# Attention products in float32r parts on two row tiles instead of stacked bf16 parts

**Profiler page.** The page is one execution under the profiler, slowest core; times in us unless marked ns, Lnnn a source line. Parts: engine busy times, 40 slices in busy tenths (PEclk is TensorE's granted clock), DMA queues, the critical chain, the costliest instruction groups (busy, mean ns, idle before and its releaser), DMA issues.

```text
span 2382.0 us, 42467 instructions
## 1 busy us (share of the span) xinstructions
PE 2104.8 (88%) x13100; PEld 1093.9 (46%) x13100; DVE 1657.8 (70%) x3195; ACT 1159.9 (49%) x1423; POOL 503.7 (21%) x495
## 2 busy tenths in 40 slices
PE   7668999999999969998899999999999699888881
PEld 3212333333333258885233333333332499877781
DVE  7666787887888056555977777777781566688882
ACT  5304665665666822223066656656668321344440
POOL 1710101000010015553100000000000205255445
PEclk9757999999999979998599999999999789999995
DMA  4661000000000080001100000000000402311113
GB/s 147 161 108 69 15 8 15 8 15 8 8 15 1 7 104 26 19 0 47 31 11 8 15 9 8 15 8 8 15 1 2 161 1 72 129 44 48 44 37 113
DMA packets 80840, 93.00 MB, mean 39 GB/s; under 512 B 11934, under 2 KB 69158, under 8 KB 80550
## 3 DMA queue, kind: packets, MB, share of 16 engines
q1 hardware_dynamic: 77608, 82.47, 13.3%
q0 software_dynamic: 3072, 8.39, 1.1%
HBM read 66.89 MB, written 29.57 MB: 40 GB/s over the span
## 4 chain that ended last, share of the span: by engine, by line
PE 61%; issue 15%; DVE 12%; POOL 6%; DMA 2%; SPq 2%; ACT 1%; DVEq 0%; POOLq 0%; ACTq 0%
PE ps L640 17%; PE ps L680 14%; PE ps L617 14%; PE ps L772 4%; DVE M L1444 4%; PE ps L773 3%; PE ps L774 3%; DVE VHH L1642 3%; POOL HL L1249 3%; DVE MXC L1405 2%; SPq L428 2%; PE ps L609 1%; DMA KSTK<-k_parts 1%; DVE VHF L1637 1%; POOL YG L1298 1%
## 5 line engine op out<-in xcount | busy, mean ns | idle before, releaser
L1405 DVE TENSOR_REDUCE MXC<-ps 128x1 f32<-128x400 f32 (+1 forms) x1792 | 904.7, 565 | 238.1 <-PE ps L617 213.3
L978 ACT ACTIVATE PR<-ps 128x1024 f32<-128x1024 f32 (+1 forms) x832 | 815.1, 1021 | 450.8 <-PE ps L680 447.6
L617 PE MATMUL ps<-KSTK,QST 96*128 96x400 bf16 (+1 forms) x1792 | 517.0, 347 | 22.2 <-DVE MXC L1405 16.4
L680 PE MATMUL ps<-QST,KSTK 99*128 99x512 bf16 (+1 forms) x1664 | 509.6, 392 | 25.7 <-issue 13.2
L640 PE MATMUL ps<-PR,VG 128*32 128x512 f32 (+1 forms) x3328 | 460.5, 626 | 1.2 <-ACT PR L978 1.2
L617 PEld LDWEIGHTS ps<-KSTK,QST 96*128 96x128 bf16 x1792 | 153.3, 100 | 566.5 <-DVE MXC L1405 481.8
L680 PEld LDWEIGHTS ps<-QST,KSTK 99*128 99x128 bf16 (+1 forms) x1664 | 160.3, 101 | 160.4 <-issue 48.0
L1183 POOL COPY VG<-V 128x768 f32 (+1 forms) x64 | 32.0, 529 | 893.3 <-PE ps L640 893.3
L772 PE MATMUL ps<-VXH,VWH 128*128 128x256 f32 x624 | 177.9, 285 | 9.3 <-DVE VHF L1637 5.0
L773 PE MATMUL ps<-VXL,VWH 128*128 128x256 f32 x624 | 178.3, 286 | 0.0
L774 PE MATMUL ps<-VXH,VWL 128*128 128x256 f32 x624 | 177.8, 285 | 0.0
(11 more groups left out here) (190 smaller groups left out, 2644.8 us busy)
## 6 DMA issues: line engine op xcount, KB each, us to landing
QST<-q_parts SPq DMA_DIRECT2D x192, 64.0 KB, 2.2
RES<-in_w SPq DMA_DIRECT2D x24, 512.0 KB, 9.8
q_parts<-PARTS SPq DMA_DIRECT2D x16, 384.0 KB, 3.0
x_by_slot<-in_zeros SPq DMA_DIRECT2D x1, 5888.0 KB, 93.6
XROWS<-x_by_slot SPq DMA_DIRECT2D x23, 256.0 KB, 2.7
y_by_slot<-YROWS SPq DMA_DIRECT2D x23, 256.0 KB, 2.1
k_parts<-PARTS SPq DMA_DIRECT2D x16, 300.8 KB, 3.3
KSTK<-k_parts SPq DMA_DIRECT2D x6, 800.5 KB
```

What stands on the lines that cost most here:

```text
L617: last = nc.tensor.matmul(ps[:, bank, 0:w], QST[0:NSTACK, bass.ds(head, 1), 128 * qt:128 * qt + 128].rearrange("p a b -> p (a b)"), KSTK[0 ...
L680: last = nc.tensor.matmul(ps[0:KROWS[j], score_bank(tail, j, half) + h % 2, :], KSTK[:, bass.ds(head, 1), 128 * j:128 * j + KROWS[j]].rear ...
L978: nc.scalar.activation(PR[p_slot(u, j, half)][0:rows, :, :], ps[0:rows, bank:bank + 2, :], ACT.Exp, scale=DH ** -0.5).then_inc(exp_done, 1)
L1405: nc.vector.reduce_max(MXC[:, pair, ch:ch + 1], ps[:, bank, 0:MAXCOLS[ch][1]], AX.X).then_inc(row_taken, 1)
```

**Old kernel.**

| What | Value |
| --- | --- |
| Median of 3 runs | 2391.97 us (2389.15 to 2397.58) |
| Span of the profiled execution | 2382.0 us |
| TensorE products busy | 2104.8 us (88%) |
| TensorE weight loads busy | 1093.9 us (46%) |
| VectorE busy | 1657.8 us (70%) |
| ScalarE busy | 1159.9 us (49%) |
| GpSimd busy | 503.7 us (21%) |
| Maxima reductions on VectorE (1,792) | 904.7 us |
| Exponentials on ScalarE (832) | 815.1 us |
| Chain that ended last | TensorE 61%, issue 15%, VectorE 12%, GpSimd 6% |

**Task.**

```python
q = (query @ Wq.T).reshape(B, Nq, h, dh).transpose(0, 2, 1, 3)
k = (key @ Wk.T).reshape(B, Nk, h, dh).transpose(0, 2, 1, 3)
v = (value @ Wv.T).reshape(B, Nk, h, dh).transpose(0, 2, 1, 3)
q = _rope(q, qpos)          # layer 0 only
k = _rope(k, kpos)
scores = jnp.einsum('bhqd,bhkd->bhqk', q, k) / jnp.sqrt(jnp.float32(dh))
attn = jax.nn.softmax(scores, axis=-1)
x = jnp.einsum('bhqk,bhkd->bhqd', attn, v)
...
x = x + attention_0(layernorm(x), ctx);  x = x + experts_0(layernorm(x))
x = x + attention_1(layernorm(x), ctx);  x = x + experts_1(layernorm(x))
```

**Modification.** q and k are cut into two float32r parts, and three products of parts are stacked: 48 rows and two for the maximum. Even heads lie in rows 0 to 49, odd heads in rows 64 to 113. The maxima pieces come in pairs of one even and one odd head, and a half of a step has one even and one odd head. The split of q and k has one ScalarE and one GpSimd operation for each piece instead of two of each; the ones are copied to KSTK from a row that VectorE sets, and the split waits for that.

```diff
-MAXCOLS = [(0, 401), (401, 400), (801, 400), (1201, 400)]
-WIDE_STEP, WIDE = 400, 401
-PRODUCTS = [(0, 0), (0, 1), (0, 2), (1, 0), (1, 1), (2, 0)]
+MAXCOLS = [(0, 400), (400, 400), (800, 400), (1199, 402)]
+WIDE = 402
+PRODUCTS = [(0, 0), (0, 1), (1, 0)]
 NSTACK = 16 * len(PRODUCTS)
+ROWS_APART = 64
...
-    KSTK = keep.take("KSTK", [NSTACK + 3, H, S], bf16)
+    KSTK = keep.take("KSTK", [128, H // 2, S], f32r)
...
-    QST = r.take("QST", [NSTACK + 3, H, QB], bf16)
+    QST = r.take("QST", [128, H // 2, QB], f32r)
...
+        def maxima_of(c):
+
+            odd, rest = c % 2, c // 2
+            return (odd, *divmod(rest, len(MAXCOLS)))
...
                 for p, (_, part) in enumerate(PRODUCTS):
-                    sp.dma_start(KSTK[16 * p:16 * p + 16, h0:h1, :],
-                                 kd[l][part].rearrange("(d h) n -> d h n", h=H)[:, h0:h1, 0:S]).then_inc(loaded, 16)
+                    for odd in range(2):
+                        row = ROWS_APART * odd + 16 * p
+                        src = kd[l][part].rearrange("(d h two) n -> d two h n", h=H // 2, two=2)
+                        sp.dma_start(KSTK[row:row + 16, h0 // 2:h1 // 2, :].bitcast(f32),
+                                     src[:, odd, h0 // 2:h1 // 2, 0:S]).then_inc(loaded, 16)
...
                 elif what == "M":
-                    pair, ch = divmod(c, len(MAXCOLS))
+                    odd, pair, ch = maxima_of(c)
                     h, qt = divmod(pair, QB // 128)
                     off, w = MAXCOLS[ch]
-                    head = kq * HG + h
+                    row = ROWS_APART * odd
                     last = nc.tensor.matmul(
                         ps[:, bank, 0:w],
-                        QST[0:NSTACK, bass.ds(head, 1), 128 * qt:128 * qt + 128].rearrange("p a b -> p (a b)"),
-                        KSTK[0:NSTACK, bass.ds(head, 1), off:off + w].rearrange("p a b -> p (a b)"),
+                        QST[row:row + NSTACK, kq * (HG // 2) + h, 128 * qt:128 * qt + 128],
+                        KSTK[row:row + NSTACK, kq * (HG // 2) + h, off:off + w],
                         start=True, stop=True)
...
                 def rows(n, j):
-                    for k in range(at[0], min(at[0] + n, len(pieces))):
+
+                    last_piece = at[0]
+                    for _ in range(n):
+                        if last_piece < len(pieces):
+                            last_piece += 2 if pieces[last_piece][0] == "M" else 1
+                    for k in range(at[0], last_piece):
...
-                        for h in (2 * half, 2 * half + 1):
-                            head = g * HG + h
+                        for odd in range(2):
+                            row, head = ROWS_APART * odd, g * (HG // 2) + half
                             last = nc.tensor.matmul(
-                                ps[0:KROWS[j], score_bank(tail, j, half) + h % 2, :],
-                                KSTK[:, bass.ds(head, 1), 128 * j:128 * j + KROWS[j]].rearrange("p a b -> p (a b)"),
-                                QST[:, bass.ds(head, 1), :].rearrange("p a b -> p (a b)"),
+                                ps[0:KROWS[j], score_bank(tail, j, half) + odd, :],
+                                KSTK[row:row + NSTACK + 2, head, 128 * j:128 * j + KROWS[j]],
+                                QST[row:row + NSTACK + 2, head, :],
                                 start=True, stop=True)
                         last.then_inc(s_ready, 1)
-                        rows(2 if (half, j) == (0, 6) else 1, j)
+                        rows(1, j)
...
-                    rows(3, j)
+                    rows(8 * (j + 1) // KT - 8 * j // KT, j)
...
-                        for c in range(2):
-                            act.wait_ge(rest1_ready, four + u0 + c + 1)
-                            nc.scalar.activation(PARTS[v][c][:, 1, 0:n], G[c][:, 0:n], ACT.Copy).then_inc(part2_ready, 1)
...
+            act.wait_ge(k_loaded, 32)
             unit_parts("k0")
```

More of the change, by code:

```diff
@@ L156, in build @@
          [place(rregion + (2 * NG - 2 + c) * 4 * QB, f"F1{c}", [128, QB], f32) for c in range(2)]]
-    G = [r.take(f"G{c}", [128, QB], f32) for c in range(2)]
-    PARTS = [[r.take(f"PARTS{v}{c}", [128, 3, QB], bf16) for c in range(2)] for v in range(2)]
     TMP = [r.take(f"TMP{c}", [128, QB], f32) for c in range(2)]
+    PARTS = [[r.take(f"PARTS{v}{c}", [128, 2, QB], f32r) for c in range(2)] for v in range(2)]
+    parts_end = r.at
+    ONEROW = place(parts_end - 2 * 4 * QB, "ONEROW", [2, S], f32)
     XC = [place((gregion if i < 4 else rregion + 2 * 4 * KC * T) + 1024 * i, f"XC{i}", [128, D], f32)
@@ L169, in build @@
     ODD = r.take("ODD", [128, QB], f32)
-    r.at += 4 * QB * (NIT // 2)
     U = r.take("U", [128, QB], f32)
+    r.at = parts_end
     R16 = r.take("R16", [128, QB // 128, HG], f32)
-    NM = r.take("NM", [NPAIR, 3, 128], bf16)
-    NMF = r.take("NMF", [NPAIR, 2, 128], f32)
+    NM = r.take("NM", [NPAIR, 2, 128], f32r)
+    NMF = r.take("NMF", [NPAIR, 128], f32)
     ZERO = r.take("ZERO", [NPAIR, 128], f32)
@@ L245, in sem @@
             return ctx.enter_context(nc.semaphore(name))
-        kd = [nc.dram_tensor(f"k_parts{l}", [3, D, SP], bf16).ap() for l in range(2)]
+        kd = [nc.dram_tensor(f"k_parts{l}", [2, D, SP], f32).ap() for l in range(2)]
         xs = nc.dram_tensor("x_by_slot", [SLOTS, D], f32).ap()
         ys = nc.dram_tensor("y_by_slot", [SLOTS, D], f32).ap()
-        qd = [nc.dram_tensor(f"q_parts{l}", [3, D, T], bf16).ap() for l in range(2)]
+        qd = [nc.dram_tensor(f"q_parts{l}", [2, D, T], f32).ap() for l in range(2)]
         pos_loaded = [sem("pos_loaded_k"), sem("pos_loaded_q")]
@@ L266, in build @@
         unit_ready, unit_free, f_ready = sem("unit_ready"), sem("unit_free"), sem("f_ready")
-        part1_ready, rest1_ready, part2_ready, part3_ready = (
-            sem("part1_ready"), sem("rest1_ready"), sem("part2_ready"), sem("part3_ready"))
+        part1_ready, part2_ready, ones_row = sem("part1_ready"), sem("part2_ready"), sem("ones_row")
         parts_stored = [[sem(f"parts_stored{v}{c}") for c in range(2)] for v in range(2)]
@@ L406, in store_parts @@
                     for c in range(2):
-                        sp.wait_ge(part3_ready, two + first + 2 * b + c + 1)
+                        sp.wait_ge(part2_ready, four + first + 2 * b + c + 1)
                         sp.dma_start(view[128 * c:128 * c + 128, :, b * n:b * n + n],
-                                     PARTS[b % 2][c][:, :, 0:n]).then_inc(parts_stored[b % 2][c], 16)
+                                     PARTS[b % 2][c][:, :, 0:n].bitcast(f32)).then_inc(parts_stored[b % 2][c], 16)
             def wait_stored(kind, blocks):
@@ L420, in load_k @@
                 for p, (_, part) in enumerate(PRODUCTS):
-                    sp.dma_start(KSTK[16 * p:16 * p + 16, h0:h1, :],
-                                 kd[l][part].rearrange("(d h) n -> d h n", h=H)[:, h0:h1, 0:S]).then_inc(loaded, 16)
+                    for odd in range(2):
[3 more added lines that the diff above has]
+                                     src[:, odd, h0 // 2:h1 // 2, 0:S]).then_inc(loaded, 16)
             def load_q(l, slot, b, g, loaded=q_loaded):
                 for p, (part, _) in enumerate(PRODUCTS):
[L427 to L430, removed]
+                    for odd in range(2):
+                        row = ROWS_APART * odd + 16 * p
+                        src = qd[l][part].rearrange("(d g h two) n -> d two g h n", g=NG, h=HG // 2, two=2)
+                        sp.dma_start(QST[row:row + 16, bass.ds(slot * (HG // 2), HG // 2), :].bitcast(f32),
+                                     src[:, odd, bass.ds(g, 1), :, bass.ds(b * QB, QB)
+                                         ].rearrange("d g h n -> d (g h) n")).then_inc(loaded, 16)
             def load_nm(l, n, slot):
                 sp.wait_ge(nm_ready, l * NIT + n + 1)
-                for s in range(3):
-                    sp.dma_start(QST[NSTACK + s:NSTACK + s + 1, bass.ds(slot * HG, HG), :],
-                                 NM[:, s, :]).then_inc(nm_loaded, 16)
+                half = NPAIR // 2
+                for odd in range(2):
+                    for s in range(2):
+                        row = ROWS_APART * odd + NSTACK + s
+                        sp.dma_start(QST[row:row + 1, bass.ds(slot * (HG // 2), HG // 2), :].bitcast(f32),
+                                     NM[half * odd:half * odd + half, s, :].bitcast(f32)).then_inc(nm_loaded, 16)
             def attention(l):
@@ L524, in visits @@
                     store_rows(n, n % 2)
+            sp.wait_ge(table_ready, 4)
+            sp.wait_ge(ones_row, 1)
+            for odd in range(2):
+                row = ROWS_APART * odd + NSTACK
+                sp.dma_start(KSTK[row:row + 2, :, :].bitcast(f32),
+                             ONEROW[:, :].unsqueeze(1).to_broadcast([2, H // 2, S])).then_inc(k_loaded, 16)
             store_parts("k0")
             wait_stored("k0", 4)
```

(41 more changed lines are left out.)

**Outcome.** The kernel now needs 6.5% more time.

The changed kernel takes 2548.02 us (median of 4 runs, 2544.04 to 2549.48) against 2390.56 us before (4 runs too): ratio 1.0655, 95% interval 1.0631 to 1.0679. It is slower by 157 us.

The account below looks back on a forecast made before the run. TensorE was taken to bound the 2.89 us attention step; relief up to VectorE's 0.39 us wait gives 358 x 0.39 = 140 us at most, about two thirds counted, 92 us: 2300 us, range 2240 to 2385.

Parts of the forecast that it names:

- The products of an even and an odd head stream at once: Attention loops: products in rows 0-49 and 64-113 run together on TensorE, saving about 0.1 to 0.15 us a pair.
- TensorE sets the pace, so 0.5 us given back to it shortens the step until VectorE's 2.50 us of reductions set the end: Attention step of 2.89 us: TensorE gets back about 0.5 us, more than VectorE's 0.39 us wait; 140 us at most.
- Three row banks filled in pairs keep part of it: Attention loops: paired banks, two tail iterations and wide maxima withhold part of the 140 us, leaving about two thirds, 92 us.
- Float32r itself costs nothing: TensorE products: 256 float32r columns follow each other at 0.12 us, about the rate of bf16.
- The strongest way to the other side: Attention loops: row tiles do not stream together, adding about 0.05 us per step, about 2412 us; chance of slower 0.14.
- The granted clock: TensorE: a granted clock that falls as TensorE idles would also make the kernel slower; no size of its own.

**Why the prediction was wrong.**

It forecast 2300 us (2240 to 2385), faster; the kernel takes 2548.02 us, slower by 6.6%, 157 us. Two causes make the loss, and a third reason kept the gain away.

The larger cause is the order of the maxima pieces in pairs. What shows it: with the pieces put back into the old order and all else changed, the kernel took 2445.12 us, about 100 us less. Pairs lengthen the mean step at full clock from 3.05 to 3.25 us, and with them an iteration spends 14.2 us (layer 0) and 15.8 us (layer 1) at half clock instead of 7.2 and 11.1 us.

The second cause is the halving of the contraction rows, which lowers TensorE's granted clock. What shows that rows do this: the kernel before with its rows cut from 99 to 51 and nothing else takes 3292.62 us, its loops at a clock of 0.50 where they had 0.91 to 1.00. In the changed kernel the overlap of the two row tiles makes good for most of it, not all: in the old order of pieces 64 us of loss remain, with steps at full clock no longer than before (3.05 and 3.06 us), so this remainder is time at half clock. In the kernel as it was changed, both causes together take the time at half clock from 424 to 749 us.

The gain stayed away because the overlap shortens nothing that set the step. In the old order, the iterations in which the clock held still last 40.3 to 40.6 us, against 39.7 to 40.0 us before.

- **"The products of an even and an odd head stream at once."** Right, and undersized. The prediction let a pair save 0.1 to 0.15 us. Measured, a score pair takes 0.23 us where it took 0.43 us in bf16, and a maxima pair 0.19 us. When the same products are forced onto one row tile, either pair takes 0.46 to 0.47 us and the kernel 2948.23 us, 400 us more than with two tiles. The Trainium skill, "TensorEngine Tiling (Array Packing)", section "Tiling Modes", says that different tiles can load weights and multiply in parallel; the traces agree, with these numbers.

- **"TensorE sets the pace, so 0.5 us given back to it shortens the step until VectorE's 2.50 us of reductions set the end."** This step failed first. VectorE's 2.50 us per step were not the next bound: it was a loop through the three PSUM banks that the maxima share, and it stood at 2.89 us already. The last maxima piece of a step needs a bank that the second reduction gives back, and the weighting stands behind that piece in program order. In the kernel before the loop is weighting 0.99 us, first maxima product to first reduction 0.38 us, two reductions about 1.11 us, and from the freed bank to the next weighting about 0.40 us. TensorE was drawn busy for 99.45 of 100 us because its own work was nearly as long: with VectorE's reductions reading half the columns and TensorE's work untouched, the kernel before took 2364.21 us and its step 2.83 us. So both bounds lay within 0.06 us of each other, and relief for TensorE alone could bring next to nothing. With the change and the old order of pieces, the loop at full clock lasts 2.96 us although the products overlap. The Trainium skill, "TensorEngine Tiling (Array Packing)", section "Performance Considerations", warns that tiling speeds up TensorE but not what empties PSUM; the traces agree: VectorE's 899.4 us of reductions stayed as they were.

- **"Three row banks filled in pairs keep part of it."** The sign was wrong. Pairs do not keep part of a gain, they lengthen the step. A step with six pieces takes 3.45 us and one with four 2.72 us on the three banks, and the mean step at full clock rises from 3.06 to 3.25 us. Of the 103 us that the old order of pieces gave back, (3.25 - 3.05) x 13 x 28 = 73 us is the shorter step; the rest goes with the time at half clock, which also shrank.

- **"Float32r itself costs nothing."** True where the weight load runs ahead, not where it doesn't. The loads of the maxima products take 0.18 to 0.19 us at full clock instead of 0.10 us. Directly behind the weighting, product and load start together, and the first reduction follows 0.48 to 0.49 us after that start, 0.38 us in the kernel before; where the load had run ahead, it is 0.38 us in the changed kernel too. That lengthens the loop by about 0.1 us.

- **The strongest way to the other side.** The rival that the prediction priced, tiles that do not stream together at about 2412 us, did not happen. The granted clock was one sentence without a price, and with too narrow a condition: "as TensorE idles". That happens too: in the kernel before, the clock fell in layer 0 behind an idle time of 3.52 us. But the halved rows were put at nothing. With 51 rows TensorE was busy 100.00 of 100 us and at half clock all the same; with 99 rows it was busy 99.45 us at full clock. The Trainium skill, "TensorE: Matmul & The Clock Gate", section "Part 1: The HAM clock gate (the "warmup" mystery)", says that the clock runs at 1.2 or at 2.4 GHz and that a monitor chooses by how busy TensorE has been. The two levels agree with the traces here, whose clock rows hold only 0.50 and 1.00; busy time as the profile draws it is not that measure in this case, and the measurement decides.

What stays open: in the paired order the clock fell in every iteration, so its price there is worked out from the lengths of steps and iterations, not read from iterations in which it held. That the rows and not the short waits for banks take the clock down in the changed kernel rests on the 51-row run and on comparing stages; a kernel with 99 rows and the same short waits was not run. One extra 128-row product per step moved the mean clock only from 0.853 to 0.857 and cost 93 us. Why the fall comes at the turn of the iteration was not tested either; there the last key tile has 65 keys and the small products of the row sums follow.

**What to carry to other kernels.**

Fewer contraction rows at the same columns were not free for TensorE here: look at the granted clock of the stretch, not at the busy share, and price the loss of the full clock as a rival when products get thinner. Before crediting a faster engine, close the loop: follow a buffer from its release round to its next release, and add up the waits; if the sum is the period, only what lies in the loop counts. And where pieces share few banks with a slower reader, be wary of issuing them in pairs: here one at a time was about 100 us faster.

**What was not expected of the hardware.**

The clock stayed at 0.50 in each 100 us from 300 to 700 us while products of 48 to 51 rows followed one another almost without a gap (TensorE busy 98 to 100 us of each 100). A step then took 5.35 us, 1.85 times that of the 99-row kernel. Products over all 128 rows, in the last experts, kept the clock at 1.00 with TensorE busy only 83 to 88% of each 20 us. And two float32r products on the same row tile take about 0.23 us each whether they have 400 or 512 columns (0.46 to 0.47 us a pair), with a 0.18 us weight load for each; with two row tiles a pair costs no more than one (0.19 and 0.23 us).
